# GRU cells and a last graph layer on one core: norms and scaled rows moved two chunks behind the cells

## The diff under test

The loops of the last phase are unrolled, and its order of work is new. Norm, inverse deviations and scaled rows of a chunk follow two or three chunks behind the cells. The inverse roots are powers of -0.5 on GpSimd in place of ScalarE's square root and VectorE's reciprocal. Groups of adj are loaded from the third chunk of the cells on, into five buffers; the ring of low parts has three in place of four. The first weight split no longer waits for x's rows, which are loaded straight into the tile that is mixed in place; the biases, the diagonal, the identity and the last layer's weights are loaded from ScalarE's queue, the row sums' parts from GpSimd's. The first two groups of the last layer are summed ahead of the last two chunks' transpositions. In the second phase a number of semaphores, used only in its other branch, become names of others. The new side of the diff, cut to its core:

```diff
-        adj_t = sbuf("p3_adj_t", [P, RING, GROUP, CHUNK])
+        adj_t = sbuf("p3_adj_t", [P, ADJ, GROUP, CHUNK])
+        low = sbuf("p3_low", [P, LOWS, GROUP, CHUNK], F32R)
...
+            def load_adj(n):
+                c, g = divmod(n, GROUPS)
+                wait(sync, low_ready, n - ADJ + 1)
+                sync.dma_start(adj_t[:, n % ADJ], io["adj_c"][c, g]).then_inc(in_adj[n % ADJ], 16)
+            def store(c):
+                sync.wait_ge(result_ready, c + 1)
+                sync.dma_start(out[c * CHUNK:(c + 1) * CHUNK, :].rearrange("(j p) h -> p j h", p=P),
+                               result[:, c % 2]).then_inc(out_done[c % 2], 16)
+            load_inputs(0)
...
+                sync.dma_start(w[:, c, IN], io[f"{cell}_w_in"]).then_inc(in_w, 16)
+                sync.dma_start(w[:, c, OF_STATE], io[f"{cell}_w_state"]).then_inc(in_w, 16)
+            load_state(0)
+            load_inputs(1)
+            load_state(1)
+            sync.dma_start(mixed[:], io["x"].rearrange("(t p) h -> p t h", p=P)).then_inc(in_x_rows, 16)
+            for c in range(2, CHUNKS):
+                load_inputs(c)
+                load_state(c)
+                load_adj(c - 2)
+            for n in range(CHUNKS - 2, LAST_TURN):
+                c, g = divmod(n, GROUPS)
+                load_adj(n)
+                if c >= 2 and g == 4:
+                    store(c - 2)
+            store(CHUNKS - 2)
+            store(CHUNKS - 1)
...
+            def invert_deviation(c):
+                pool.wait_ge(moments_ready, c + 1)
+                at = slice(c * ROWS, (c + 1) * ROWS)
+                nc.gpsimd.tensor_scalar(variance[:, at], moments[:, at, 1], EPS, None, ALU.add) \
+                  .then_inc(variance_ready, 1)
+                pool.wait_ge(variance_ready, c + 1)
+                nc.gpsimd.tensor_tensor(inverse[:, at], variance[:, at], power[:, 0:ROWS], ALU.pow) \
+                  .then_inc(inverse_ready, 1)
...
+            for c in range(CHUNKS):
+                if c:
+                    state_change(CELLS * c - 1, NODE, 1 - c % 2)
+                    add_cells(c - 1)
+                pool.wait_ge(in_state[c % 2], 16 * (c // 2 + 1))
+                state_change(CELLS * c, EDGE, c % 2)
+                if c >= 2:
+                    invert_deviation(c - 2)
+            state_change(CELLS * CHUNKS - 1, NODE, 1)
+            add_cells(CHUNKS - 1)
+            invert_deviation(CHUNKS - 2)
+            invert_deviation(CHUNKS - 1)
             own_rows(0)
+            for c in range(1, CHUNKS):
                 own_rows(c)
+                invert_second(c - 1)
+            invert_second(CHUNKS - 1)
...
+            def round_adj(n):
+                act.wait_ge(in_adj[n % ADJ], 16 * (n // ADJ + 1))
+                if n < RING:
+                    act.wait_ge(gates_summed, CELLS * CHUNKS)
+                    act.wait_ge(inputs_low_ready, CHUNKS)
+                else:
+                    act.wait_ge(group_done, n - RING + 1)
+                nc.scalar.copy(high[:, n % RING], adj_t[:, n % ADJ]).then_inc(high_ready, 1)
...
+            for c in range(CHUNKS):
                 n = CELLS * c
+                if c < CHUNKS - 1:
+                    high_inputs(c + 1)
+                if c:
                     new_state(n - 1, NODE)
                 gate_values(n, EDGE)
+                if c >= 3:
+                    scale_rows(c - 3)
                 new_state(n, EDGE)
                 gate_values(n + 1, NODE)
+            round_adj(0)
             new_state(CELLS * CHUNKS - 1, NODE)
+            scale_rows(CHUNKS - 3)
+            round_adj(1)
+            scale_rows(CHUNKS - 2)
+            round_adj(2)
+            scale_rows(CHUNKS - 1)
+            for n in range(3, LAST_TURN):
+                c, g = divmod(n, GROUPS)
+                round_adj(n)
+                if c and g == 1:
+                    gather_end(c - 1)
+                if c and g == 4:
+                    positive(c - 1)
+            gather_end(CHUNKS - 1)
+            positive(CHUNKS - 1)
...
+            def split_low(n):
                 dve.wait_ge(high_ready, n + 1)
+                wait(dve, group_done, n - LOWS + 1)
...
+            def norm(c):
+                dve.wait_ge(inverse_ready, c + 1)
+                for t in rows_of(c):
+                    last = nc.vector.tensor_scalar(mixed[:, t], mixed[:, t], moments[:, t, 0:1], inverse[:, t:t + 1],
+                                                   ALU.subtract, ALU.mult)
+                last.then_inc(normed, 1)
+            def scaled_rest(c):
+                dve.wait_ge(scaled_high_ready, c + 1)
+                for t in rows_of(c):
+                    last = nc.vector.scalar_tensor_tensor(scaled_low[:, t], mixed[:, t], degree[:, t:t + 1],
+                                                          scaled_high[:, t].bitcast(F32), ALU.mult, ALU.subtract)
+                last.then_inc(scaled_low_ready, 1)
             def second_mix(c):
...
+            dve.wait_ge(w_high_ready, 1)
+            nc.vector.tensor_tensor(w_low[:], w[:], w_high[:].bitcast(F32), ALU.subtract) \
+              .then_inc(w_low_ready, 1)
...
+            for c in range(CHUNKS):
+                n = CELLS * c
+                if c < CHUNKS - 1:
+                    low_inputs(c + 1)
+                if c == 2:
+                    dve.wait_ge(in_rest, 32)
+                    dve.wait_ge(in_x_rows, 16)
+                if c >= 3:
+                    scaled_rest(c - 3)
+                if c >= 2:
+                    mix(c - 2)
+                gate(n, EDGE)
+                if c:
+                    blend(c - 1, n - 1, NODE)
+                if c >= 2:
+                    row_stats(c - 2)
+                gate(n + 1, NODE)
+                if c >= 2:
+                    norm(c - 2)
+                blend(c, n, EDGE)
+            split_low(0)
+            blend(CHUNKS - 1, CELLS * CHUNKS - 1, NODE)
+            mix(CHUNKS - 2)
+            row_stats(CHUNKS - 2)
+            scaled_rest(CHUNKS - 3)
+            norm(CHUNKS - 2)
+            split_low(1)
+            mix(CHUNKS - 1)
+            row_stats(CHUNKS - 1)
+            scaled_rest(CHUNKS - 2)
+            norm(CHUNKS - 1)
+            split_low(2)
+            scaled_rest(CHUNKS - 1)
+            for n in range(3, LAST_TURN):
+                c, g = divmod(n, GROUPS)
+                split_low(n)
+                if c and g == 5:
+                    second_mix(c - 1)
+                if c and g == 7:
+                    second_norm(c - 1)
...
+            def sum_group(n):
+                c, g = divmod(n, GROUPS)
+                bank = ps_gathered[c % 2][:]
+                if g == 0:
+                    wait(pe, gathered_ready, c - 1)
+                if c == 0:
+                    pe.wait_ge(scaled_low_ready, g + 1)
+                pe.wait_ge(low_ready, n + 1)
+                for k in range(GROUP):
+                    t = g * GROUP + k
+                    adj_high, adj_low = high[:, n % RING, k], low[:, n % LOWS, k]
+                    nc.tensor.matmul(bank, scaled_high[:, t, :], adj_high, start=t == 0, stop=False)
+                    nc.tensor.matmul(bank, scaled_high[:, t, :], adj_low, start=False, stop=False)
+                    last = nc.tensor.matmul(bank, scaled_low[:, t, :], adj_high, start=False, stop=False)
+                last.then_inc(group_done, 1)
...
+            for c in range(CHUNKS):
+                if c == 2:
+                    pe.wait_ge(in_rest, 32)
+                chunk(c)
+            pe.wait_ge(act_gates, CELLS * CHUNKS - 1)
+            pe.wait_ge(pre_ready, CELLS * CHUNKS - 1)
+            sum_group(0)
+            pe.wait_ge(act_gates, CELLS * CHUNKS)
+            turn(CHUNKS - 2)
+            sum_group(1)
+            turn(CHUNKS - 1)
             pe.wait_ge(in_w1, 16)
+            for n in range(2, LAST_TURN):
+                c, g = divmod(n, GROUPS)
+                sum_group(n)
+                if c and g == 1:
+                    rows_out(c - 1)
+                if g == GROUPS - 1:
+                    add_own(c)
```

More of the change, by code:

```diff
@@ L557, in attention_phase @@
         out_rows = semaphore("p1_out_rows")
+        in_any_x = in_stage[0]
+        in_any_rows = in_stage[1]
+        in_any_adj = in_adj[0]
+        in_any_e = in_scores
+        any_step = powers_ready
+        any_masked = masked
+        any_att_ready = rounded_ready
+        any_turned = looked
+        any_weighed = weighed
+        any_part = gathered_part
+        any_gathered_ready = high_ready
+        inverse_step = diag_cleared
+        inverse_ready = inverted
+        head_summed = head_done
+        by_head_ready = heads_added
+        pair_ready = two_added
+        support_ready = misc_ready
+        support_turned = misc_taken
         def misc_of_choice(c):
@@ L1247, in update_phase @@
         IN, OF_STATE = 0, 1
+        ADJ = 5
+        RING = 4
+        LOWS = 3
+        LAST_TURN = GROUPS * CHUNKS
```

(189 more changed lines are left out.)

244 lines of the change are left out of this document (60 added, 184 removed).

## What the kernel has to compute

```python
node_output = _gru_cell(edge_support, h, node_Wih, node_Whh, node_bih, node_bhh)
edge_output = _gru_cell(node_support, h, edge_Wih, edge_Whh, edge_bih, edge_bhh)
# one cell: r, z = sigmoid(ir + hr), sigmoid(iz + hz); n = tanh(inn + r * hn)
#           (1.0 - z) * n + z * hstate
x = _layernorm(x + de[:, None] * edge_output + dn[:, None] * node_output)
# last layer
A_hat = adj + eye
d_inv_sqrt = sum(A_hat, axis=1) ** (-0.5)
out = d_inv_sqrt[:, None] * A_hat * d_inv_sqrt[None, :] @ (x @ W.T)
x = _layernorm(x + relu(out))
```

## Where the time went without the edit

| | us |
|---|---|
| time, median of 3 runs (1527.2 to 1530.86) | 1527.92 |
| the profiled execution's own time | 1533.01 |
| its span in the trace | 1531.2 |
| busy: TensorE / VectorE / ScalarE / GpSimd | 1357.2 / 1293.6 / 1106.5 / 512.7 |
| first product of the cells at | 1204.9 |
| first product of the last layer at | 1309.6 |
| last product of the last layer's groups at | 1520.2 |

### Its profile

How to read it: one execution, slowest core, us unless ns; L and a number is a source line. 1 busy time by engine, 2 the same in 40 slices (tenths; PEclk the granted TensorE clock), 3 DMA queues, 4 the chain that set the end, 5 groups by cost and what they waited for, 6 DMA issues and landing times. The chain is left out here.

```text
span 1531.2 us, 19203 instructions
## 1 busy us (share of the span) xinstructions
PE 1357.2 (89%) x6272; PEld 932.4 (61%) x6272; DVE 1293.6 (84%) x1235; ACT 1106.5 (72%) x1058; POOL 512.7 (33%) x340
## 2 busy tenths in 40 slices
PE   6999999638999999999999999999997586699997
PEld 5655555325666666666666666666664464477785
DVE  4888888647999999999999999999996389978896
ACT  5988999357887887787878878777664364657673
POOL 0000000013546546546555455455554043010100
PEclk9999999859999999999999999999999798899999
DMA  8877777383555555555545555553231623589993
GB/s 294 277 268 278 264 277 267 96 318 109 167 167 163 172 166 168 169 165 161 171 158 173 168 165 168 165 166 117 83 90 50 192 93 128 192 316 335 344 361 151
DMA packets 71892, 295.93 MB, mean 193 GB/s; under 512 B 8813, under 2 KB 14445, under 8 KB 53917
## 3 DMA queue, kind: packets, MB, share of 16 engines
q1 hardware_dynamic: 68108, 288.41, 55.7%
q10 hardware_dynamic: 3696, 6.46, 1.2%
HBM read 288.38 MB, written 6.46 MB: 193 GB/s over the span
## 5 line engine op out<-in xcount | busy, mean ns | idle before, releaser
L692 POOL TENSOR_TENSOR p_weighted_low<-p_weighted,p_weighted_high 128x640 fp32r<-128x640 f32 x256 | 405.3, 1583 | 385.4 <-ACT p_weighted_high L798 385.4
L798 ACT CAST p_weighted_high<-p_weighted 128x1536 fp32r<-128x1536 f32 x256 | 378.7, 1479 | 178.2 <-DVE p_weighted L970 171.1
L970 DVE TENSOR_TENSOR p_weighted<-p_ps_look,p_adj_t 128x1536 f32<-128x1536 f32 x256 | 449.6, 1756 | 59.3 <-DVE p_weighted_low L978 39.9
L978 DVE TENSOR_TENSOR p_weighted_low<-p_weighted,p_weighted_high 128x896 fp32r<-128x896 f32 x256 | 307.0, 1199 | 0.4 <-ACT p_weighted_high L798 0.4
L1142 PE MATMUL p_ps_gathered<-p_weighted_high,x_high 128*128 128x512 f32 x768 | 243.4, 418 | 0.1
L1142 PE MATMUL p_ps_gathered<-p_weighted_low,x_high 128*128 128x512 f32 x768 | 227.1, 397 | 0.6 <-POOL p_weighted_low L692 0.5
L1142 PE MATMUL p_ps_gathered<-p_weighted_high,x_low 128*128 128x512 f32 x768 | 227.0, 397 | 0.0
L322 DVE TENSOR_TENSOR p_low<-p_adj_t,p_high 128x2048 fp32r<-128x2048 f32 x64 | 146.4, 2287 | 33.7 <-PE p_ps_masks L405 29.1
L1142 PEld LDWEIGHTS p_ps_gathered<-p_weighted_high,x_high 128*128 128x128 f32 x768 | 134.1, 188 | 61.6 <-issue 32.3
L1585 DVE TENSOR_TENSOR p_low<-p_adj_t,p_high 128x2048 fp32r<-128x2048 f32 x64 | 144.8, 2289 | 29.9 <-ACT p_high L1554 29.8
L1142 PEld LDWEIGHTS p_ps_gathered<-p_weighted_low,x_high 128*128 128x128 f32 x768 | 144.7, 189 | 38.4 <-DVE p_weighted_low L978 1.9
(11 more groups left out here) (147 smaller groups left out, 1812.2 us busy)
## 6 DMA issues: line engine op xcount, KB each, us to landing
p_adj_t<-in_adj_c SPq DMA_DIRECT2D x138, 1024.0 KB, 5.5
p_stage<-in_adj SPq DMA_DIRECT2D x128, 512.0 KB, 3.8
p_adj_t<-in_adj_c SPq DMA_DIRECT2D x108, 512.0 KB, 3.5
p_diag<-in_diag_row ACTq DMA_DIRECT2D x8, 256.0 KB, 4.1
p_x_cols<-in_x_cols SPq DMA_DIRECT2D x1, 2048.0 KB, 7.9
neighbour_sums<-p_sums ACTq DMA_DIRECT2D x8, 256.0 KB, 3.8
edge_support<-p_support_t ACTq DMA_DIRECT2D x8, 256.0 KB, 2.3
p_inputs<-neighbour_sums SPq DMA_DIRECT2D x8, 256.0 KB, 2.9
```

The lines of the kernel that those rows point to most:

```text
L692: nc.gpsimd.tensor_tensor(columns(weighted_low, m)[:, 0:POOL_COLUMNS], columns(weighted, m)[:, 0:POOL_COLUMNS], columns(weighted_high, m)[ ...
L798: nc.scalar.copy(weighted_high[:, m % LEAD], weighted[:, m % LEAD]).then_inc(high_ready, 1)
L970: nc.vector.tensor_tensor(weighted[:, m % LEAD], ps_look[:], adj_t[:, i % ADJ, k].unsqueeze(1).broadcast_to([P, HEADS, CHUNK]), ALU.mult). ...
L978: nc.vector.tensor_tensor(columns(weighted_low, m)[:, POOL_COLUMNS:], columns(weighted, m)[:, POOL_COLUMNS:], columns(weighted_high, m)[:, ...
```

## A guess before measuring

VectorE was taken to bound the cells and the last layer's first chunk, and adj's loads nearly the rest of that layer. Terms: -7 + 4 + 8 + 1 - 4 = about +2 us, so 1530 us, range 1516 to 1543.

## On the chip

The kernel now needs 0.76% more time.

| | before | after |
|---|---|---|
| time, median of 7 runs each, us | 1530.86 | 1541.41 |
| ratio of the times, 95% interval | | 1.0076 (1.0059 to 1.0093) |
| span of the profiled execution, us | 1531.2 | 1539.3 |
| start to first product of the cells | 1204.9 | 1197.8 |
| first to last product of the cells | 83.2 | 110.1 |

The change is slower by 0.76%. By stretches of the profiled spans it is -7.1, +26.9, -0.9, -11.4 and +0.6, together +8.1 us; the medians differ by 10.6 us, as the profiled execution of the kernel before took 1533.01 us, above its median. (The last phase begins 0.9 us later in this profile, at 1186.7 us for 1185.8, for no reason of the change.)

What follows compares the result with a forecast made beforehand.

Steps and rivals of the forecast that it cites:

- moved work: Norms and scaled rests, some 20 us, go from the last layer's saturated first chunk into the cells; sum about zero.
- The order at the turn: At the turn to the last layer, VectorE waits for the mix behind two groups of twelve products, about 8 us.
- GpSimd's power: Norms wait for GpSimd's addition and power: about 0.7 us in each of six chunks, 4 us; 1 us at the end.
- The early start: Before the first product, the 10.37 us wait for x's rows goes, leaving about 7 us of gain.
- The fifth buffer: In the last layer, it and an earlier queue of loads give back perhaps 4 of ScalarE's 35.7 us waiting for adj.
- the strongest way to a faster kernel: VectorE's waits vanish behind other work and the layer's loads run without gaps: -7, -4, another -3, near 1514 us.

## Afterwards

### Why the direction was right and the size was not

The forecast was 2 us more than 1527.92 us, so 1530 us, with 1516 to 1543 as its range. The changed kernel took 1541.41 us for 1530.86, 10.6 us more, near the upper end of the range. The direction was hardly forecast: slower had a chance of 0.39 and faster 0.34. Step by step:

- **The main cause, and the step that missed: moved work.** The changed kernel is slower mainly because norms and scaled rows stand in the cells (11 us), then because of the order at the turn to the last layer (8 us); the fifth buffer gives about 11 us back. The prediction said that the norms and the rests (the low parts) of the scaled rows, some 20 us, go from one stretch that VectorE fills into another, where "the sum there is about zero"; it added 4 us for waits for GpSimd's power. With the norms and scaled rows taken out of the cells again, and the last transpositions put ahead of the first groups, the kernel took 1521.11 us; with the transpositions alone put ahead, 1532.22 us. So the place of the norms and scaled rows, waits for the power included, costs 11 us for the 4 priced: the profiles show 18 us more in the cells and only 3.6 us less in the first chunk of the last layer.

  Over both stretches VectorE was busy for 9.2 us more and idle for 5.2 us more. The busy time grew mostly because work beside GpSimd was dearer: 20 norms took 9.8 us of VectorE in the cells, while 32 took 9.8 us in the first chunk (all 32 norms took 15.0 us for 9.8), and the gates' first operation rose from 727 to 883 ns, 2.0 us in all. Most of the idle time came in the first chunk: VectorE, relieved of 7.4 us of busy time, stood idle there for 3.8 us more, as it now waited 3.1 us for GpSimd's power and 2.1 us for TensorE to free a low part's buffer. Where VectorE had been busy for 48.75 of 50.7 us, it was busy for 41.37 of 47.1 us, so half of the relief was lost to waits.
- **The order at the turn: right.** Forecast was about 8 us of VectorE waiting for the mix behind two groups of products; the trace has 3.69 and 5.54 us, and putting the transpositions ahead brought the ratio to the kernel before from 1.0076 to 1.0022, about 8 us.
- **GpSimd's power: right in the waits.** Forecast were 4 us in the cells and 1 us at the end. VectorE waited 4.0 us for it in the cells; at the end, from the moments to the last norm, it was 1.46 us for 0.65. What those waits cost in time is part of the 11 us above and was not measured by itself.
- **The early start: right at the first product, less behind it.** TensorE began 7.1 us earlier, as forecast. The first mix came only 3.7 us earlier (1228.4 for 1232.1), because the biases were issued behind x's rows and the last of them landed 9.57 us after its issue, where the kernel before, which issued them ahead, had 2.5 to 3.2 us; the prediction had put no price on what else stands behind those rows. In the kernel before, that start alone brought 4 us (ratio 0.9974), with the second chunk's inputs behind x's rows.
- **The fifth buffer: right in sign, far too small.** "Perhaps 4" of 35.7 us of waits for adj were to be given back; the waits fell to 5.9 us, and the last seven chunks became 11.4 us shorter. With four buffers the changed kernel took 1551.19 us, ratio 1.0148 for 1.0076, some 11 us more; in the profiles 8.0 us of that are in those chunks. TensorE is busy for all of 165.0 us there at the full clock once the loads keep up. Loads without gaps were half of what the prediction named as the strongest way to a faster kernel; the other half, VectorE's waits vanishing behind its other work, did not come.

That the time fell into the range is in part luck: the moved work cost 7 us more than priced, and the buffer gave 7 us more than forecast. The measured terms, -4 for the start, 11, 8 and 1 for what was added and -11 for the buffer, make about +5 us of the 10.6. The rest is open, and the profiles put it in the cells: with norms and scaled rows out of them they still take 90.4 us for 83.2 from the first product to the last, and end at 1289.2 us for 1288.1; as the phase began 1.9 us later in that profile, less than 1 us of the earlier start is left there. VectorE is busy for less time than in the kernel before (54.39 us for 61.32 from 1219 us on), but waits 9.6 us for inputs, whose loads stand behind a group of adj in the queue; loading adj later in the changed order made no difference (ratio 1.0085), and it was not tried with the norms out. Nor was the ring of three low parts in place of four tried by itself.

### What to carry to other kernels

Work moved from one full stretch to another isn't free: price it at the new place with what runs beside it there, and check that the old place has no other limit close under the one that is relieved. An operation that another engine waits for belongs ahead of bulk work in its queue; here twelve products ahead of a transposition stopped VectorE twice, for about 8 us. Where waits for loads are spread over many groups, one more buffer can remove most of them, but their sum isn't the gain: here 35.7 us of waits on ScalarE fell to 5.9, and the time by about 11 us, since TensorE, behind ScalarE, had been busy for 168.98 of 176 us of those chunks even before.

### What the hardware showed

VectorE and GpSimd held each other up when they ran side by side. Of the norm's tiles in the cells most took 0.34 us and single ones up to 1.43 us, when GpSimd's change of state (1.29 us) ran beside them. In the kernel before, a cell's last operation on VectorE took 1.70 us beside it and 0.69 us otherwise, so the new order moved this cost more than it made it: that operation's group fell from 18.0 to 11.1 us, and the norms' rose from 8.9 to 15.1 us. GpSimd's power on 128 x 4 took 1.04 us in the cells, but 2.93 us in the median in the last layer, where VectorE runs splits of 2.28 us. The Trainium skill, page "SBUF — State Buffer", section "Who interferes with whom", states that VectorE and GpSimd share a pair of ports, and that where a VectorE instruction in one of the modes that use both of its ports meets GpSimd, the one that issues first holds the pair for its whole instruction while the other blocks. The two lengths of the same norm agree with it: 1.43 us is 1.09 us over the usual 0.34, less than one change of state. That the norm runs in such a mode isn't shown here.

A power on GpSimd took 5.47 us for 128 x 32 values. TensorE's clock fell along with its waits for the mix: with the norms in the cells it waited 24.0 us there and its mean granted clock between 1219 and 1308 us was 0.86 of 2.4 GHz; with norms and scaled rows out of the cells it was 11.6 us and 0.95, and in the kernel before 8.1 us and 0.98. After a wait of 6.27 us its products came every 0.43 us at first and every 0.23 us later.
